# Gathering the first seven groups of an attention loop during the stage before it, with hoisted offset loads

### What is the reference?

```python
# graph attention of layer 0
h = (x @ W).reshape(n, HEADS, OUT_C)
a1 = jnp.sum(h * attn_l, axis=-1)
a2 = jnp.sum(h * attn_r, axis=-1)
src, dst = (edge_index[0], edge_index[1])
e = jax.nn.leaky_relu(a1[src] + a2[dst], negative_slope=0.2)
ex = jnp.exp(e - jax.ops.segment_max(e, dst, num_segments=n)[dst])
alpha = ex / jax.ops.segment_sum(ex, dst, num_segments=n)[dst]
out = jax.ops.segment_sum(h[src] * alpha[:, :, None], dst, num_segments=n)
# mixer of layer 0 (its context is made before the mixing stage)
out = jnp.einsum('bnhd,bhdv->bnhv', q, context).reshape(b, n, c)
hgate = jax.nn.gelu(xn @ Wg1 + bg1, approximate=False)
gate = jax.nn.sigmoid(hgate @ Wg2 + bg2)
out = out * gate @ Wproj + bproj
```

### Which lines change?

The ring and the semaphores of its arrivals are made before the mixing stage, and the mixing stage's GpSimd program gathers groups 0 to 6 (56 tiles): 14 tiles ahead of its first addition, and one more per block from block 8 on. The attention loop's own gathers begin at group 7. To make room in memory, the mixing stage keeps its transposed input in a ring of four quads in place of all blocks, and `here` lies in the space of `wqc`. In the steps of both gather loops each group or block number is asked for once and kept in a Python name.

```diff
@@ mix_out
+    QUADS = 4
+    early = [(g, j) for g in range(R) for j in range(G)]
+    first_ones = len(early) - (NB - 7)
-        xt = sb("xt", [P, NB, C])
+        xt = sb("xt", [P, QUADS * 4, C])
...
                 def load_x(i):
                     lo, hi = quads[i]
+                    at = i % QUADS * 4
+                    if i >= QUADS:
+                        sp.wait_ge(gated, KC * (i - QUADS + 1))
+                    sp.dma_start(xt[:, at:at + hi - lo, :], xd[:, lo:hi, :]).then_inc(x_in[i % QUADS], 16)
...
                 for b in range(NB):
+                    if b % 4 == 0 and b // 4 + QUADS < NQ:
+                        load_x(b // 4 + QUADS)
                     sp.wait_ge(added, b + 1)
...
             @block.gpsimd
             def _(p):
+                def bring(n):
+                    g, j = early[n]
+                    gather_one(p, k.h_dram, k.src_at, ring, g, j, (gathered, gathered_late))
+                for n in range(first_ones):
+                    bring(n)
                 p.wait_ge(joined, 1)
                 for b in range(NB + 8):
                     if b < NB:
                         p.tensor_tensor(rows(b), rows(b), bias[:, 0, :], ALU.add).then_inc(biased, 1)
+                    if 8 <= b < NB + 1:
+                        bring(first_ones + b - 8)
                     if b >= 8:
                         p.wait_ge(added, b - 7)
                         p.memset(rows(b - 8, XW), 0.0)
@@ gathers
+def gather_one(p, table, rows, ring, g, j, halves, gathered=None):
+    if halves is not None and g >= 1 and j % HALF_G == 0:
+        half = j // HALF_G
+        p.wait_ge(halves[half][(g - 1) % R], 16 * HALF_G * ((g - 1) // R + 1))
+    p.indirect_dma_start(ring[:, (g % R) * G + j, :], None, table,
+                         bass.IndirectOffsetOnAxis(ap=rows[:, g * G + j:g * G + j + 1], axis=0)
+                         ).then_inc((halves[j // HALF_G] if halves is not None else gathered)[g % R], 16)
-        for g in range(z.NGT):
+        for g in range(begin, z.NGT):
             if g >= R:
                 p.wait_ge(room, g - R + 1)
             p.sem_inc(go, 1)
             for j in range(z.tiles(g)):
+                gather_one(p, table, rows, ring, g, j, halves, gathered)
@@ attend, TensorE (VectorE and the other loop in the same way)
+                    g3 = group(3) if n3 else None
+                    b2 = block_no(2) if n2 else None
...
-                        spread_nodes(pe, k, psB, group(3), 0)
-                        spread_nodes(pe, k, psB, group(3), 1).then_inc(spread, 1)
+                        spread_nodes(pe, k, psB, g3, 0)
+                        spread_nodes(pe, k, psB, g3, 1).then_inc(spread, 1)
...
                         for j in range(G):
                             pe.matmul(psL_v[:, j, :, :], hot_t[:, u % 2, j * P:(j + 1) * P],
-                                      split[:, ds(block_no(2) * LW, LW)], start=True, stop=True)
+                                      split[:, ds(b2 * LW, LW)], start=True, stop=True)
@@ graph_network
+        ring = held.enter_context(nc.sbuf_tensor("ga_ring", [P, R * G, HROW], F32))
+        with semaphores(nc, "gr_") as sem:
+            gathered = [sem(f"gathered{s}") for s in range(R)]
+            gathered_late = [sem(f"gathered_late{s}") for s in range(R)]
+            mix_out(nc, z, k, S, wqc, ratio, ring, gathered, gathered_late)
+            attend(nc, z, k, S, ring, gathered, gathered_late, wqc)
```

More of the change, by code:

```diff
@@ L662, in _, with mix_out @@
                 t.then_inc(worked, 1)
-def mix_out(nc, z, k, S, wqc, ratio):
+def mix_out(nc, z, k, S, wqc, ratio, ring, gathered, gathered_late):
     NB = z.NB
@@ L696, in mix_out @@
                              "timed", "projected", "added", "biased"))
-        x_in = [sem(f"x_in{i}") for i in range(NQ)]
+        x_in = [sem(f"x_in{i}") for i in range(QUADS)]
         saved = [sem(f"saved{u}") for u in range(4)]
@@ L718, in load_x @@
                     lo, hi = quads[i]
-                    sp.dma_start(xt[:, lo:hi, :], xd[:, lo:hi, :]).then_inc(x_in[i], 16)
+                    at = i % QUADS * 4
+                    if i >= QUADS:
+                        sp.wait_ge(gated, KC * (i - QUADS + 1))
+                    sp.dma_start(xt[:, at:at + hi - lo, :], xd[:, lo:hi, :]).then_inc(x_in[i % QUADS], 16)
                 for dst, src in first:
@@ L724, in _ @@
                     sp.dma_start(dst, src).then_inc(of_weights, 16)
-                for i in range(1, NQ):
+                for i in range(1, QUADS):
                     load_x(i)
                 for b in range(NB):
+                    if b % 4 == 0 and b // 4 + QUADS < NQ:
+                        load_x(b // 4 + QUADS)
                     sp.wait_ge(added, b + 1)
@@ L764, in part @@
                     lo, hi = quads[i]
-                    return xt[:, lo:hi, kc * P:(kc + 1) * P]
+                    at = i % QUADS * 4
+                    return xt[:, at:at + hi - lo, kc * P:(kc + 1) * P]
                 def spread(ps, i):
@@ L770, in hide @@
                 def hide(i):
-                    pe.wait_ge(x_in[i], 16)
+                    pe.wait_ge(x_in[i % QUADS], 16 * (i // QUADS + 1))
                     if i >= 2:
@@ L884, in _, with gather_groups @@
                     flags_of(past // G + 2)
-def gather_groups(nc, z, block, k, table, rows, ring, gathered, room, go, halves=None):
+def gather_one(p, table, rows, ring, g, j, halves, gathered=None):
[5 more added lines that the diff above has]
+                         ).then_inc((halves[j // HALF_G] if halves is not None else gathered)[g % R], 16)
+def gather_groups(nc, z, block, k, table, rows, ring, gathered, room, go, halves=None, begin=0):
     @block.gpsimd
     def _(p):
-        for g in range(z.NGT):
+        for g in range(begin, z.NGT):
             if g >= R:
@@ L948, in spread_nodes, with attend @@
                      k.node_rows[:, ds(g // 64 * GE + half * 512, 512)], start=True, stop=True)
-def attend(nc, z, k, S):
+def attend(nc, z, k, S, ring, gathered, gathered_late, spare):
     A2 = 2 * HEADS
@@ L966, in attend @@
         sb = lambda n, s, d=F32: c.enter_context(nc.sbuf_tensor("ga_" + n, s, d))
-        ring = sb("ring", [P, R * G, HROW])
         flags = sb("flags", [GH, 2 * G * P], BF16)
@@ L973, in attend @@
         apart = sb("apart", [P, GE])
-        here = sb("here", [P, z.NCH * P])
+        here = spare[:].rearrange("p k n -> p (k n)")[:, 0:z.NCH * P]
         ends = sb("ends", [P, G, HEADS])
@@ L990, in attend @@
         psS = c.enter_context(nc.psum_tensor("ga_psS", [P, 2, 512], F32))
-        gathered = [sem(f"gathered{s}") for s in range(R)]
-        gathered_late = [sem(f"gathered_late{s}") for s in range(R)]
         flagged = [sem(f"flagged{s}") for s in range(2)]
@@ L1019, in _ @@
                 v.tensor_tensor(parts[:, :, :, 4], left, parts[:, :, :, 3], ALU.subtract)
-                v.tensor_scalar(here[:], k.pair_node[:], k.place[:, 0:1], -1.0, ALU.add, ALU.mult)
+                v.tensor_scalar(here, k.pair_node[:], k.place[:, 0:1], -1.0, ALU.add, ALU.mult)
         numbers(nc, k, sem, psN)
@@ L1023, in attend @@
             report_groups(nc, z, block, k, gathered, ready, room, messages, BASE - 1, flags, flagged, gathered_late)
-            gather_groups(nc, z, block, k, k.h_dram, k.src_at, ring, gathered, room, go, halves=(gathered, gathered_late))
+            gather_groups(nc, z, block, k, k.h_dram, k.src_at, ring, gathered, room, go,
+                          halves=(gathered, gathered_late), begin=R)
             def slot(g):
@@ L1152, in step @@
                     s1, s2 = (u + 1) % 2, u % 2
+                    g1 = group(1) if n1 else None
+                    g3 = group(3) if n3 else None
+                    g4 = group(4)
+                    last_block = block_no(-1) if before else None
                     if n1:
-                        mine = k.a12[:, ds(block_no(1) * A2, A2)]
-                        halves = split[:, ds(block_no(1) * LW, LW)].rearrange("p (h a) -> p h a", a=PARTS)
+                        b1 = block_no(1)
+                        mine = k.a12[:, ds(b1 * A2, A2)]
+                        halves = split[:, ds(b1 * LW, LW)].rearrange("p (h a) -> p h a", a=PARTS)
                     if n2:
-                        tops = k.a12[:, ds(block_no(2) * A2, A2)]
-                        pieces = split[:, ds(block_no(2) * LW, LW)].rearrange("p (h a) -> p h a", a=PARTS)
+                        b2 = block_no(2)
+                        tops = k.a12[:, ds(b2 * A2, A2)]
+                        pieces = split[:, ds(b2 * LW, LW)].rearrange("p (h a) -> p h a", a=PARTS)
                     v.wait_ge(turned, now)
                     if n3:
-                        lasts = k.last[:, ds(group(3) * G, G)].unsqueeze(2).to_broadcast([P, G, HEADS])
+                        lasts = k.last[:, ds(g3 * G, G)].unsqueeze(2).to_broadcast([P, G, HEADS])
```

(24 more changed lines are left out.)

### What did one profiled run look like?

The page is one execution under the profiler, slowest core; times in us unless marked ns, Lnnn a source line. Parts: engine busy times, 40 slices in busy tenths (PEclk is TensorE's granted clock), DMA queues, the critical chain, the costliest instruction groups (busy, mean ns, idle before and its releaser), DMA issues. The chain is left out here.

```text
span 6391.6 us, 105530 instructions
## 1 busy us (share of the span) xinstructions
PE 4990.3 (78%) x26690; PEld 3580.6 (56%) x26691; DVE 4147.2 (65%) x9620; ACT 1548.5 (24%) x3080; POOL 3637.2 (57%) x3844
## 2 busy tenths in 40 slices
PE   7957777777777775899799997777777777666694
PEld 5535555555555554898544444655555555555583
DVE  6338999999989997425740004777777777666454
ACT  2213333333333333454433330000000000000341
POOL 4457777777777773502200005777777777776524
PEclk9979999999898886899999998888888888888597
DMA  5334444444444443323344443333333333333344
GB/s 176 102 87 109 113 113 113 113 113 113 113 113 113 113 112 125 130 77 100 104 163 170 174 173 120 110 109 108 109 109 109 109 109 109 107 105 95 134 149 150
DMA packets 367332, 762.41 MB, mean 119 GB/s; under 512 B 92114, under 2 KB 232432, under 8 KB 354352
## 3 DMA queue, kind: packets, MB, share of 16 engines
q0 software_dynamic: 175104, 491.59, 27.2%
q1 hardware_dynamic: 185024, 262.86, 12.2%
q10 hardware_dynamic: 7056, 6.43, 0.3%
HBM read 562.75 MB, written 199.66 MB: 119 GB/s over the span
## 5 line engine op out<-in xcount | busy, mean ns | idle before, releaser
L900 POOL DMA_INDIRECT rg_ring<-y_dram,src_at x1612 | 1526.8, 947 | 1263.9 <-POOLq L938 773.2
L900 POOL DMA_INDIRECT ga_ring<-h_dram,src_at x1612 | 1530.3, 949 | 507.7 <-issue 469.4
L1748 PE MATMUL rg_psS<-rg_ring,rg_hot_w 128*128 x4000 | 1148.2, 451 | 398.3 <-SPq L876 303.3
L1748 PEld LDWEIGHTS rg_psS<-rg_ring,rg_hot_w 128*128 128x128 f32 x4000 | 901.6, 230 | 640.9 <-issue 477.8
L1074 PE MATMUL ga_psS<-ga_msg,ga_hot 128*128 128x280 f32 x4000 | 1189.9, 453 | 49.8 <-DVE ga_msg L1214 44.9
L1074 PEld LDWEIGHTS ga_psS<-ga_msg,ga_hot 128*128 128x128 f32 x4000 | 843.7, 219 | 319.3 <-DVE ga_msg L1214 102.6
L1865 DVE TENSOR_SCALAR rg_hot_t<-rg_psB,pair_node,place 128x1024 bf16<-128x1024 f32 x253 | 338.6, 1338 | 585.7 <-PE rg_psB L947 585.7
L1553 PE MATMUL rr_psY<-rr_wr,rr_xt 128*128 128x512 f32 x1568 | 676.0, 594 | 3.4 <-DMA rr_xt<-x_dram 3.4
L1214 DVE SCALAR_TENSOR_TENSOR ga_msg<-ga_psW,ga_ring 128x2112 f32<-128x2112 f32 x251 | 587.1, 2339 | 0.0
L1553 PEld LDWEIGHTS rr_psY<-rr_wr,rr_xt 128*128 128x128 f32 x1568 | 298.7, 191 | 378.7 <-issue 374.5
L2293 PE MATMUL f_psH<-f_xt,f_now 128*128 128x128 f32 x2688 | 350.0, 281 | 48.4 <-DVE f_now L2586 39.2
(11 more groups left out here) (403 smaller groups left out, 6752.8 us busy)
## 6 DMA issues: line engine op xcount, KB each, us to landing
y_dram<-rr_y SPq DMA_DIRECT2D x98, 1024.0 KB
f_x<-xg_dram SPq DMA_DIRECT2D x224, 128.0 KB
yg_dram<-f_work SPq DMA_DIRECT2D x224, 128.0 KB
ga_ring<-h_dram,src_at POOLq DMA_INDIRECT x1612
rg_ring<-y_dram,src_at POOLq DMA_INDIRECT x1612
rr_xt<-x_dram SPq DMA_DIRECT2D x98, 128.0 KB, 3.8
f_w<-L_ffn_W SPq DMA_DIRECT2D x16, 512.0 KB, 6.2
h_dram<-op_row SPq DMA_DIRECT2D x49, 136.0 KB, 2.1
```

The lines of the kernel that those rows point to most:

```text
L900: p.indirect_dma_start(ring[:, (g % R) * G + j, :], None, table, bass.IndirectOffsetOnAxis(ap=rows[:, g * G + j:g * G + j + 1], axis=0)).t ...
L1748: o = pe.matmul(psS[:, u % 2, 0:C], hot_w[:, u % 2, j, :], rows[:, j, :], start=j == 0, stop=j == G - 1)
```

### How long did it take before?

| | before |
|---|---|
| median of 3 runs | 6392.16 us (6389.6 to 6394.48) |
| span of the profiled execution | 6391.6 us |
| TensorE busy in the span | 4990.3 us (78%) |
| VectorE | 4147.2 us (65%) |
| GpSimd | 3637.2 us (57%) |
| last addition of the mixing stage starts | 373.7 us |
| gathers of the attention loop start | 385.9 to 2411.7 us |
| its messages (L1214) start | 436.7 to 2464.3 us |

### What happened to the run time?

Faster: a run takes 1.0% less time than it did.

The kernel takes 6327.5 us after the change against 6390.9 us before it: 63.4 us less. The ratio is 0.9897, with a 95% interval of 0.9885 to 0.9909. The profiled executions differ by about the same, 6391.6 - 6326.7 = 64.9 us, so their traces can be set against each other.

What follows compares the result with a forecast made beforehand. The prediction took GpSimd's gathers to pace the attention loop: 42 us from group 7's earlier start, plus 10 from hoisted loads, minus 10 given back (5 ring waits, 2 barrier, 3 slip), made 42, so 6350 us, range 6334 to 6368.

Steps and rivals of the forecast that it cites:

- The loop is paced by the gathers at 1.25 us each: Attention loop: GpSimd's 1612 gathers set the pace, 1.25 us each and 10.0 us per group of eight.
- Group 7 starts when message 0 frees a place: Head of the attention loop: message 0 finished near 412, group 7 starting near 414 instead of 456, 42 us earlier.
- The chain of opening steps that leads to message 0: Attention loop's opening: from near 388, five links of 1, 3, 5, 6 and 7 us, message 0 finished near 412.
- A ring that is full early makes GpSimd wait 5 us more: Attention loop's ring: filled early, it makes GpSimd wait some 5 us more for places, a loss.
- the forecast sign: Attention loop's ring: GpSimd's waits for places were to grow, by some 5 us.
- Eight matmuls spread by loads are what slows the unrolled steps: Unrolled opening steps: eight matmuls per step, each with 0.66 us of issue before it, close up after the change.
- The last unrolled steps of both loops give 10 us: Ends of both gather loops: hoisted loads in the last unrolled steps give perhaps 10 us.
- The mixing stage slips 3 us and a barrier costs 2: Mixing stage: 3 us of slip allowed for 70 us of extra GpSimd work; one more barrier costs about 2.
- the danger that the early gathers stretch each block's turn on GpSimd: Mixing stage, rival: turns stretch over 1 us beyond its pace, 49 blocks lose some 50 us, time 6400; no separate chance.
- The hardware loop's body gains nothing: Body of the hardware loops: it already held its offsets, so nothing changes there.

Runs made afterwards that it cites:

- that one hoist: Kernel with the seven early groups, plus TensorE's block number for its eight one-hot matmuls loaded once per unrolled step in both loops: 6349.0 us, ratio 0.9929.

### Why the time fell by 63 us, and where the prediction was wrong

The prediction was 6350 us (6334 to 6368), 42 us less than before. The direction held, and group 7 started sooner for the reason given; but the waits in the ring went the other way than forecast and the ends of the loops gave more, and the time came out at 6327.5 us, below the range.

**The main cause.** GpSimd gathers at a fixed pace, and the loop ends when the last gather is used. So the time is won at the head of the loop: the last gather stands at 2365.8 us where it stood at 2411.7, 45.9 us sooner, because group 7, the first that needs a place used before, starts at 416.0 us in place of 456.2 and a wait of 6.1 us ahead of group 11 is gone. Both halves of the change are needed for it, the early gathers and the hoisting (each step loads a group or block number once and not for every use). With the early gathers alone the kernel gained 22.6 us of 6405.0, with the hoisted loads alone 21.5, and with both 69.9 of 6395.3 on another chip (63.4 of 6390.9 in the first measurement). Without hoisting, the first five steps stay near 13 us each, places of the ring come free too slowly, and a lead of 36.9 us at group 7 has shrunk to 20.8 us at group 11. The rest lies behind the last gathers: 11.4 us at the end of the attention loop and 5.3 us at the end of layer 1's loop, where the same loads stood in the last unrolled steps. From the last gather of the attention loop to the next stage it was 62.7 us before and 62.6 with the early gathers alone, but 50.5 with the hoisting alone. The sum of the two profiled executions: 40.2 + 5.7 + 11.4 + 5.3, and 2.3 in all else, is 64.9 us.

Point by point:

- *The loop is paced by the gathers at 1.25 us each: right.* From group 7 to the last gather it took 1949.9 us for 1555 gathers, 1.254 each, and 1955.5 before, of which 5.7 is the vanished wait. Between 440 and 2366 us GpSimd issues one gather after the other while the DMA engines are busy 0.41 of the time. The Trainium skill, "Perfetto Trace Analysis", section "DMA Instruction — SWDGE (GPSIMD)", says that what the profile shows of such a DMA ends when its descriptors are made, not when the data has moved. The trace agrees: in the execution with three early groups, whose profile gives the landing, a gather is shown 0.95 us long and lands 2.7 to 3.6 us after its issue.
- *Group 7 starts when message 0 frees a place, near 414 us, 42 us sooner, less 3 us of slip and 2 of a barrier: right, and the size lucky.* Message 0 is the first that VectorE makes, and its end frees the first place of the ring. Group 7 started at 415.97, 40.2 us sooner, where 42 - 5 = 37 were forecast. The chain of opening steps that leads to message 0 was expected from 388 to 412; it ran from 396.4 to 415.1. So it began 8.4 us late and not 5, and took 18.8 us in place of 24: two errors that partly cancel. From the end of message 0 to the gather it was 0.8 us where 2 were allowed. That message 0 is the limit, and not the number of early gathers, was shown by gathering only five groups early: ratio 0.989, as with seven (0.9897), with a wait of 2.0 us for the place ahead of group 7. With three groups the kernel took 20.0 us more than with five.
- *A ring that is full early makes GpSimd wait 5 us more: this step failed.* It waited 5.7 us less. Two things were misread. The 38.4 us given in the waits of the kernel before as waits for a place were 107 gaps, nearly all of them the 0.30 us that stand ahead of every gather; only one, of 6.1 us, was a wait. And that one had a cause in reach of the change: the first steps of the loop, with messages at 436.7, 449.0, 462.3, 475.7 and 488.6 us, were slow by their own loads, and made the ring's places late. The prediction counted the hoisting in the chain up to message 0, and forgot the five steps after it. They fell to 7 to 8.4 us. With the early gathers alone the forecast sign was right: from group 7 to the last gather it then took 1970.8 us, 15.2 more than before.
- *Eight matmuls spread by loads are what slows the unrolled steps: only half of it.* With that one hoist and the early gathers the kernel took 6349.0 us, and the whole change on the same chip 6325.5. The first steps took 9.8 to 11.4 us with it and 7 to 8.4 with all of the hoisting. The prediction looked at TensorE's gaps alone; in one such step VectorE idled 3.3 us in gaps without a releaser, and 0.7 us in one with all of the hoisting.
- *The last unrolled steps of both loops give 10 us: mis-sized.* They gave 11.4 + 5.3 = 16.7 us. In the attention loop VectorE's last addition no longer waits 4.9 us for TensorE.
- *The mixing stage slips 3 us and a barrier costs 2: mis-sized, 8.6 us in all.* From first to last addition the mixing stage took 125.3 us before and 125.4 after, so the danger that the early gathers stretch each block's turn on GpSimd, 50 us in all, did not come. Its last addition came 5.5 us later, but 3.1 of that stood already before the first early gather: two groups of matmuls at the end of the opening stage took 3.78 us each in place of 1.99 (after a start 0.4 us sooner), at a granted clock of 0.50 (1.2 GHz) in place of 1.00 (2.4 GHz). In a second execution of the whole change one of the two took 3.42 us. Why the clock was lower there stays open. The other 2.3 us lie between the mixing stage's first load and its first addition, 33.1 us after and 30.8 before; this took 32.5 us with the hoisting alone and 30.1 with five groups gathered early, so the early gathers are not shown to cause it. From the last addition to VectorE's first work in the next stage it was 6.4 us where it had been 3.3, so 3.1 us for the 2 allowed. With three early groups it was 3.8 us and with five 5.1, so it is no fixed cost of a barrier; why it grows is not shown.
- *The hardware loop's body gains nothing: consistent with the runs.* With the hoisting alone the stretch from group 7 to the last gather was 1955.9 us, as before, with gathers 1.258 us apart in place of 1.254 and no wait; being paced by the gathers, it would not show a small gain of the other engines.

In numbers, the 42 us forecast lacks 5 + 5.7 us at the ring, 6.7 us at the ends of the loops, 40.2 - 37 = 3.2 us at group 7 and 2.3 us elsewhere: 42 + 10.7 + 6.7 + 3.2 + 2.3 = 64.9.

### What carries over to other kernels?

A loop that is paced by a producer is shortened at its head and behind its last item; look for what frees the first places of the ring, step by step until the pace is steady, and not only for the first one. Work taken out ahead of the loop pays only up to the moment at which the consumer can give a place back: here five groups did as well as seven. Read a line of waits by its count and its longest one before its sum: 107 waits of 38.4 us in total held a single real wait.

### What did the runs show that was not expected?

Reading one number from a table ahead of an instruction held up TensorE by 0.55 to 0.58 us ahead of most of the matmuls, eight to a step, in the unrolled steps of the kernel before:

```profile
424.74 0.21 PE L1095 MATMUL ga_psX<-ga_split,ga_hot_t 128*128 x1 [0.56 <-issue]
425.50 0.21 PE L1095 MATMUL ga_psX<-ga_split,ga_hot_t 128*128 x1 [0.56 <-issue]
```

The Trainium skill, "DMA: Bandwidth & Descriptors", section "Latency and other measured facts", gives about 600 ns as the floor of a `tensor_load`. The gaps here, in which such a load stands, are near it and a little below. Spread over TensorE and VectorE, these loads made the first unrolled steps 12.4 to 13.4 us long where the same steps with single loads took 7 to 8.4.

The gathers' pace differs between executions by some 0.3%: from the first to the last of layer 1's 1612 gathers it took 2016.3 us after the change and 2021.4 and 2023.0 in the executions with the hoisting alone and with three early groups, though nothing around them had changed. Over one loop that is 5 to 7 us, as much as some of the terms above, so a term of that size is sure only where a single wait shows it, as the 6.1 us ahead of group 11 do.
